# Two places for the q and k parts of a graph-attention kernel, and shared places for four small tensors

## The diff under test

`qk_parts` gets a second place. Chunks 0 and 2 write the first, chunk 1 the second. ScalarE's eviction of chunk 1 now waits for the transfers of chunk 1 of the graph before, and that of chunk 2 for those of chunk 0 of the same graph; chunk 0 waits as before. Four small tensors lose their own place and take that of another: `x_rstd` that of `x_var`, `c_stats` that of `x_stats`, `c_rstd` that of `c_var`, `row_scale` that of `inv_sum`.

```diff
-        x_rstd = sb("x_rstd", [P, NB])
+        x_rstd = x_var
...
-        c_stats = sb("c_stats", [P, NB, 6])
+        c_stats = x_stats
...
-        c_rstd = sb("c_rstd", [P, NB])
+        c_rstd = c_var
...
-        qk_parts = sb("qk_parts", [P, 2 * 2, NODES], F32R)
+        qk_parts = sb("qk_parts", [P, 2, 2 * 2, NODES], F32R)
...
-        row_scale = sb("row_scale", [P, 2 * PAIRS])
+        row_scale = inv_sum
...
-                                 qk_parts[:, q_part:k_part + 1:k_part - q_part, :].bitcast(F32))\
+                                 qk_parts[:, c % 2, q_part:k_part + 1:k_part - q_part, :].bitcast(F32))\
...
-                    h, half, copies = ((g - 1, 0, 2), (g, 0, 1), (g, 1, 1))[c]
+                    h, half, copies = ((g - 1, 0, 2), (g - 1, 1, 1), (g, 0, 1))[c]
...
-                    act.activation(qk_parts[:, 0, :], tile[:, 0:NODES], ACT.Copy, scale=0.5 * float(H) ** -0.5)
-                    act.activation(qk_parts[:, 2, :], tile[:, NODES:2 * NODES], ACT.Copy).then_inc(proj_hi.sem, 1)
+                    act.activation(qk_parts[:, c % 2, 0, :], tile[:, 0:NODES], ACT.Copy, scale=0.5 * float(H) ** -0.5)
+                    act.activation(qk_parts[:, c % 2, 2, :], tile[:, NODES:2 * NODES], ACT.Copy).then_inc(proj_hi.sem, 1)
...
-                    dve.scalar_tensor_tensor(out=qk_parts[:, 1, :], in0=tile[:, 0:NODES],
-                                             scalar=0.5 * float(H) ** -0.5, in1=qk_parts[:, 0, :].bitcast(F32),
+                    dve.scalar_tensor_tensor(out=qk_parts[:, half, 1, :], in0=tile[:, 0:NODES],
+                                             scalar=0.5 * float(H) ** -0.5, in1=qk_parts[:, half, 0, :].bitcast(F32),
```

More of the change, by code:

```diff
@@ L916, in run @@
                 elif kind == "QK":
-                    tile = banks[BANK[step]]
+                    tile, half = banks[BANK[step]], step[1] % 2
                     dve.wait_ge(proj_hi.sem, proj_hi.at(g, PROJ_SPLIT[step] + 1))
-                    dve.scalar_tensor_tensor(out=qk_parts[:, 1, :], in0=tile[:, 0:NODES],
-                                             scalar=0.5 * float(H) ** -0.5, in1=qk_parts[:, 0, :].bitcast(F32),
+                    dve.scalar_tensor_tensor(out=qk_parts[:, half, 1, :], in0=tile[:, 0:NODES],
+                                             scalar=0.5 * float(H) ** -0.5, in1=qk_parts[:, half, 0, :].bitcast(F32),
                                              op0=ALU.mult, op1=ALU.subtract)
-                    dve.tensor_tensor(qk_parts[:, 3, :], tile[:, NODES:2 * NODES], qk_parts[:, 2, :].bitcast(F32),
-                                      ALU.subtract).then_inc(proj_free.sem, 1)
+                    dve.tensor_tensor(qk_parts[:, half, 3, :], tile[:, NODES:2 * NODES],
+                                      qk_parts[:, half, 2, :].bitcast(F32), ALU.subtract).then_inc(proj_free.sem, 1)
                 elif kind == "V":
```

## The computation

```python
h = relu(layernorm(x)); x = x + L0(h, adj)      # two layers of masked bilinear attention
h = relu(layernorm(x)); x = x + L1(h, adj)      # 12-head attention, head size 32
# inside L1
q = (x @ Wq.T).reshape(b, n, 12, 32);  k = (x @ Wk.T).reshape(b, n, 12, 32)
v = (x @ Wv.T + bv).reshape(b, n, 12, 32)
scores = einsum('bqhd,bkhd->bhqk', q, k) * 384 ** -0.5 + bias   # bias = 2 * adj
p = softmax(where(any(scores != 0), scores, -inf))
out = einsum('bhqk,bkhd->bqhd', nan_to_num(p), v).reshape(b, n, 384) @ Wo.T + bo
```

## The kernel as it stood

| what | us |
|---|---|
| median of 3 runs | 1832.24 |
| lowest, highest run | 1831.98, 1832.99 |
| time of the profiled execution | 1835.22 |
| span of the profiled execution | 1833.5 |
| busy: TensorE (PE) | 1811.4 |
| busy: VectorE (DVE) | 1633.7 |
| busy: ScalarE (ACT) | 1316.6 |
| busy: GpSimd (POOL) | 572.5 |

### One profiled run, no edit

How to read it: one execution, slowest core, us unless ns; L and a number is a source line. 1 busy time by engine, 2 the same in 40 slices (tenths; PEclk the granted TensorE clock), 3 DMA queues, 4 the chain that set the end, 5 groups by cost and what they waited for, 6 DMA issues and landing times.

```text
span 1833.5 us, 47675 instructions
## 1 busy us (share of the span) xinstructions
PE 1811.4 (99%) x13992; PEld 1722.0 (94%) x13992; DVE 1633.7 (89%) x5291; ACT 1316.6 (72%) x3734; POOL 572.5 (31%) x852
## 2 busy tenths in 40 slices
PE   8999999999999999999999999999999999999997
PEld 8999999999999999999999999999999999999986
DVE  6799899999899998899998999998999988998986
ACT  3377677787776777767776777877767777677776
POOL 2333232333232332322332323332323323223322
PEclk9999999999999999999999999999999999999999
DMA  5222332222332232332223322223322323222222
GB/s 213 70 79 84 108 112 74 94 83 83 112 108 70 83 101 83 112 97 80 74 89 105 112 75 94 83 83 112 107 71 83 101 83 112 97 80 81 70 93 93
DMA packets 146029, 171.64 MB, mean 94 GB/s; under 512 B 9408, under 2 KB 132288, under 8 KB 145856
## 3 DMA queue, kind: packets, MB, share of 16 engines
q1 hardware_dynamic: 145984, 171.09, 28.6%
HBM read 57.80 MB, written 12.58 MB: 38 GB/s over the span
## 4 chain that ended last, share of the span: by engine, by line
PE 94%; DVE 3%; issue 1%; ACT 1%; DMA 1%; DVEq 0%; POOL 0%; ACTq 0%
PE ps_bank L1006 65%; PE ps_bank L1143 9%; PE ps_bank L1095 7%; PE ps_bank L1165 5%; PE ps_bank L1128 5%; PE ps_bank L1053 2%; PE ps_bank L1102 1%; DMA weight_room<-in_w 1%; DVE neg_t L949 0%; ACT prob L753 0%; DVE g_lo L884 0%; DVE any_t L957 0%; DVE z L839 0%; PE ps_bank L1038 0%; PE ps_bank L1174 0%
## 5 line engine op out<-in xcount | busy, mean ns | idle before, releaser
L762 ACT ACTIVATE prob<-prob,row_scale 128x256 f32<-128x256 f32 x746 | 334.1, 502 | 149.8 <-DVE row_scale L970 149.7
L753 ACT ACTIVATE prob<-neg_t,neg_max 128x256 f32<-128x256 f32 x768 | 382.6, 502 | 66.4 <-DVE neg_max L949 33.5
L949 DVE CUSTOM_DVE_ANT_0 neg_t<-ps_bank,adj_c 128x256 f32<-128x256 f32 x768 | 292.3, 418 | 51.8 <-PE ps_bank L1128 40.2
L773 ACT ACTIVATE prob_t<-ps_bank 128x512 f32<-128x512 f32 x384 | 224.8, 595 | 94.1 <-PE ps_bank L1143 86.0
L957 DVE TENSOR_REDUCE any_t<-neg_t 128x2 f32<-128x512 f32 x384 | 258.7, 675 | 0.3 <-issue 0.2
L1143 PE MATMUL ps_bank<-ident,prob 128*128 128x128 f32 x1536 | 217.2, 273 | 4.1 <-POOL prob L673 2.6
L658 POOL TENSOR_TENSOR h_lin_lo<-h_lin,h_lin_hi 128x384 fp32r<-128x384 f32 x128 | 121.1, 947 | 262.0 <-ACT h_lin_hi L726 262.0
L1143 PEld LDWEIGHTS ps_bank<-ident,prob 128*128 128x128 f32 x1536 | 179.6, 141 | 12.5 <-issue 5.8
L713 ACT ACTIVATE g_hi<-ps_bank 128x512 fp32r<-128x512 f32 x192 | 114.2, 595 | 90.6 <-PE ps_bank L1006 90.6
L1006 PE MATMUL ps_bank<-hT_hi,w_hi_left 128*128 128x256 f32 x576 | 167.5, 291 | 2.0 <-DVE hT_lo L811 1.5
L1006 PE MATMUL ps_bank<-hT_hi,w_lo_left 128*128 128x256 f32 x576 | 161.1, 280 | 0.0
(11 more groups left out here) (137 smaller groups left out, 5782.1 us busy)
## 6 DMA issues: line engine op xcount, KB each, us to landing
qk_stack<-qk_parts SPq DMA_DIRECT2D x384, 256.0 KB, 2.6
x_in<-in_x SPq DMA_DIRECT2D x32, 384.0 KB, 3.2
x<-in_x SPq DMA_DIRECT2D x32, 384.0 KB, 3.1
out<-acc SPq DMA_DIRECT2D x31, 384.0 KB, 2.5
adj_n<-in_adj SPq DMA_DIRECT2D x32, 256.0 KB, 2.9
adj_tr<-in_adj_t SPq DMA_DIRECT2D x32, 256.0 KB, 2.9
adj_c<-in_adj SPq DMA_DIRECT2D x32, 256.0 KB, 2.8
weight_room<-in_w SPq DMA_DIRECT2D x4, 576.0 KB, 4.3
```

Of the source, the lines that this page charges most:

```text
L753: ins = act.activation(prob[:, k % PROB_BUFS, i, :], neg_t[:, k % 2, i, :], ACT.Exp, bias=neg_max[:, col:col + 1], scale=-1.0, accum_out=r ...
L762: ins = act.activation(prob[:, k % PROB_BUFS, i, :], prob[:, k % PROB_BUFS, i, :], ACT.Copy, scale=row_scale[:, col:col + 1])
L773: act.activation(prob_t[:, :, 2 * pr:2 * pr + 2, qb * P:(qb + 1) * P], banks[BANK[step]][:, :].rearrange("p (a b m) -> p a b m", a=NB, b=2 ...
L949: ins = dve.tensor_tensor_reduce(neg_t[:, k % 2, i, :], banks[BANK[step]][:, i * NODES:(i + 1) * NODES], adj_c[:, qb, :], -2.0, BIG, ALU.a ...
```

## Measured

The kernel needs nearly the same time, 0.2% less.

The changed kernel took 1829.84 us (median of 20 runs, 1826.35 to 1833.44), the kernel before 1833.42 us (20 runs, 1830.57 to 1839.08). The ratio is 0.998, with a 95% interval of 0.9974 to 0.9986: a gain of about 3.6 us, small but clear of noise. The granted TensorE clock was 0.998 in both profiled executions.

What follows compares the result with a forecast made beforehand. TensorE was taken to bound the kernel, busy 1811.4 us of the 1833.5 us span. With 0.2 us gained and 0 for shared tensors and addresses, the forecast was 1832.0 us, range 1830.0 to 1834.0.

Steps and rivals of the forecast that it cites:

- the waits removed hardly exist: ScalarE's wait before evicting chunk 1 or 2: idle once in 96 evictions, 0.4 us, and then for TensorE's product.
- the gain would be 0.2 us: Whole kernel: of at most 1.4 us of idle time that could be touched, 0.2 us was counted as gained.
- The sum: Idle time of ScalarE, VectorE and TensorE around the chunks: at most 0.4 + 0.5 + 0.5 = 1.4 us touchable.
- the shared small tensors cost nothing: Small tensors sharing places: same operations, each written and read in the same order, so cost 0.
- the new addresses have no price in the rows: Later tensors lie at other addresses in SBUF; the prediction saw no price for this in its profile rows.
- a way to be slower, by 9 us: New addresses slow TensorE's streamed operands by 0.5% of 1811.4 us, giving 1841 us; slower by over 0.2% had chance 0.05.

## Looking back

### Why the prediction was wrong

The prediction was no change, 1832.0 us in 1830.0 to 1834.0; the kernel took 1829.84 us, a gain of about 0.2%, small but clear of noise, and just outside the range. The kernel before took 1833.42 us in these runs, and not the 1832.24 us from which the prediction started, so the gain was missed by more than the time: 0.2 us forecast, 3.6 us measured. In the following, a chunk is one of the three parts of the q and k projections, 18 products on TensorE each, and a turn is one pass of the loop over graphs.

- **That the waits removed hardly exist: right.** ScalarE's idle time before evicting q and k was 0.4 us in all before and 0.3 us after, and TensorE's wait for stacked chunks 0.5 and 0.6 us. With the second place and its waits alone, every other tensor left where it was, the kernel took 1833.61 us against 1833.04, ratio 1.0002, interval 0.9992 to 1.0012.
- **That the gain would be 0.2 us: about right for the waits, and for them only.** With the new waits alone a turn stayed at 55.653 us, so they gained nothing that shows; the times cannot resolve 0.2 us. The sum had no other term that gains.
- **That the shared small tensors cost nothing: no run shows a cost of their operations.** VectorE was busy 1633.7 us before and 1631.8 us after. But sharing also moved what lies behind them in SBUF.
- **That the new addresses have no price in the rows: this step failed.** The prediction named the addresses and set them to zero, and thought of them only as a way to be slower, by 9 us. The new layout is the whole effect. With every tensor laid out as in the changed kernel, but the q and k parts used as before with the old waits, the kernel took 1829.66 us against 1833.04, ratio 0.9981, and a turn took 55.500 us, as in the changed kernel.

The main cause: the new layout lets the products of cT with the q and k weights follow each other every 113.3 ns in all three chunks, where before two chunks of three ran at 117.8 ns. TensorE is busy through the whole loop (1300.00 of the 1300.00 us from 300 to 1600 in both traces), so this goes straight into the time. Eighteen products at 4.5 ns (117.8 less 113.3) would be 81 ns a chunk. By the starts of the products, chunk 0 became 76 ns shorter (2120 to 2044), chunk 1 58 ns shorter (2118 to 2060), and chunk 2, quick already, 10 ns longer: 124 ns net, of the 153 ns by which a turn of the loop became shorter. Twenty-seven turns make 4.1 us; the medians differ by 3.6 us, the two profiled spans by 5.0 us.

That the pace hangs on layout is shown in both directions: only moving the tensors from `qk_stack` on made all three chunks run at 117.8 ns and the kernel slower, at 1836.73 us against 1833.04; only moving those up to cT left one such chunk, at 1831.26 us. Each of these kernels also shares some of the small tensors, and no run tried the sharing with all else in place; TensorE reads none of the tensors that share.

What stays open is how an address sets the pace. It is not the address of the product's own operands alone. With only the tensors from `qk_stack` on moved, chunk 2 went from 113.3 to 117.8 ns a step (2043 to 2123 ns in all), though cT, the weights and its PSUM bank lay where they had lain. And in the kernel before, chunk 1 ran at 117.8 ns in each turn of the loop, where score products stand just ahead of it, yet this is chunk 1 of a graph ahead of the loop, just behind transposes (timeline of TensorE, second and last of its 18 products):

```profile
125.64 0.28 PE L1006 MATMUL ps_bank<-cT_lo,w_hi_q 128*128 128x256 f32 x1
...
127.45 0.28 PE L1006 MATMUL ps_bank<-cT_hi,w_lo_k 128*128 128x256 f32 x1
```

Sixteen steps in 1.81 us are 113 ns each, with the same operands at the same addresses; the step from the first product to the second, not shown, took 0.20 us. So a chunk seems to fall into one of the two paces by how the products ahead hand over to it, and the layout seems to decide that; this is argued from the traces and was not tried by itself. Which single tensor matters was not tried either.

The Trainium skill, "TensorE: Matmul & The Clock Gate", section "Back-to-back issue gap", gives N / 2.4 + 2.5 ns for the isolated gap at the full clock, without the weight loads that stand between the products here; by estimate that is 109.2 ns for 256 columns. Both paces here, 113.3 and 117.8 ns, lie above it, and the measurement decides.

### What to carry to other kernels

Where one engine is busy all through a loop, a change that removes no wait can still move the time by moving tensors: compare the length of a turn and the start-to-start steps of the bounding engine's instructions before crediting the idea of the change. A change that needs other room should be run against a twin that has its layout but not its logic; here that twin showed the whole gain, and the logic alone showed none. A layout that costs 0.2% or gives 0.2% by chance can also hide or feign what a change of that size really does.

### What the runs showed of the hardware

- The products of cT with the q and k weights, 128x128 with 256 columns, have two steady paces on the same operands, 113.3 and 117.8 ns from start to start at a granted clock of 1.00, and hold one of them through all or nearly all of a chunk of 18. Other products of the same shape in this kernel, those of hT, step mostly by 113 to 120 ns, in a mixture.
- Layout, with the sharing of small tensors that goes with it, moved the kernel from 1829.66 to 1836.73 us, 0.4%, with the same work and the same waits. The Trainium skill, "SBUF — State Buffer", section "Operand start alignment", says that an operand must start at a multiple of its element size. All layouts here keep to that, and no run here shows another limit on where a tensor may lie, but they were not equally quick.
- The pace repeats exactly: a turn is 55.653 us in both kernels with the layout of before and 55.500 us in both with the layout of after.
